# Fills, first maximum pass, unit products and tail order rearranged in a gated cross-attention kernel

**Profile.** The page is one execution under the profiler, slowest core; times in us unless marked ns, Lnnn a source line. Parts: engine busy times, 40 slices in busy tenths (PEclk is TensorE's granted clock), DMA queues, the critical chain, the costliest instruction groups (busy, mean ns, idle before and its releaser), DMA issues.

```text
span 291.6 us, 5597 instructions
## 1 busy us (share of the span) xinstructions
PE 250.4 (86%) x1916; PEld 169.3 (58%) x1916; DVE 194.3 (67%) x478; ACT 169.2 (58%) x364; POOL 115.7 (40%) x154
## 2 busy tenths in 40 slices
PE   2683569999999999999999999969869979999950
PEld 2572456656767667667677656536446855665520
DVE  7656757889797888787877883530320329797476
ACT  2261015766586586576667775645775465666692
POOL 8800710932264064154330510480191599950000
PEclk9998557999999999999999999969999999999995
DMA  5446732422503504303204200000000000000025
GB/s 159 131 143 223 233 84 76 134 88 81 206 15 113 183 25 144 131 8 126 94 4 147 74 4 2 3 2 0 2 0 2 0 0 0 1 2 1 0 83 208
DMA packets 24604, 21.41 MB, mean 73 GB/s; under 512 B 3793, under 2 KB 24529, under 8 KB 24561
## 3 DMA queue, kind: packets, MB, share of 16 engines
q1 hardware_dynamic: 23472, 20.39, 21.0%
q10 hardware_dynamic: 576, 0.52, 0.5%
q0 software_dynamic: 528, 0.14, 0.4%
HBM read 5.97 MB, written 2.10 MB: 28 GB/s over the span
## 4 chain that ended last, share of the span: by engine, by line
PE 76%; SPq 7%; DVE 5%; ACT 5%; issue 3%; DMA 3%; DVEq 1%; ACTq 0%
PE bank L559 17%; PE bank L649 11%; PE bank L589 10%; PE bank L692 9%; PE bank L721 8%; PE bank L553 6%; SPq L310 5%; PE bank L597 5%; PE bank L712 3%; PE bank L670 2%; PE bank L730 2%; DMA q_st<-max_t 2%; ACT probs L1029 1%; DVE k_lo L1270 1%; DVE x L1387 1%
## 5 line engine op out<-in xcount | busy, mean ns | idle before, releaser
L1206 DVE TENSOR_REDUCE neg_max<-bank 128x2 f32<-128x512 f32 x128 | 82.2, 684 | 30.7 <-PE bank L589 30.7
L1029 ACT ACTIVATE probs<-bank 128x512 f32<-128x512 f32 x128 | 69.9, 603 | 23.0 <-PE bank L597 22.9
L589 PE MATMUL bank<-k_st,q_st 63*128 63x256 f32 x256 | 49.1, 328 | 12.1 <-DVE neg_max L1206 8.1
L589 PEld LDWEIGHTS bank<-k_st,q_st 63*128 63x128 f32 x256 | 34.9, 201 | 28.1 <-issue 16.0
L597 PE MATMUL bank<-q_st,k_st 64*128 64x256 f32 x256 | 47.3, 316 | 2.2 <-ACT probs L1029 2.2
L649 PE MATMUL bank<-probs,v_sl 128*32 128x256 f32 x512 | 41.8, 398 | 0.6 <-ACT probs L1029 0.6
L597 PEld LDWEIGHTS bank<-q_st,k_st 64*128 64x128 f32 x256 | 33.4, 191 | 5.6 <-issue 3.0
L449 POOL TENSOR_TENSOR var_eps<-mean_var_all,eps 128x2 f32<-128x2 f32 x8 | 1.6, 196 | 85.5 <-DVE mean_var_all L1247 85.5
L721 PE MATMUL bank<-v_sl,w_sb 128*128 128x512 f32 x48 | 23.7, 616 | 1.9 <-ACT v_sl L947 1.4
L449 POOL TENSOR_TENSOR var_eps<-mean_var,eps 128x2 f32<-128x2 f32 x8 | 1.6, 195 | 49.8 <-DVE mean_var L1230 49.7
L495 POOL TENSOR_SCALAR xr<-x,mean_var_all,rstd_all 128x256 f32<-128x256 f32 x16 | 21.2, 1329 | 0.0
(11 more groups left out here) (188 smaller groups left out, 509.7 us busy)
## 6 DMA issues: line engine op xcount, KB each, us to landing
q_st<-q_hi SPq DMA_DIRECT2D x32, 128.0 KB, 2.1
k_st<-k_hi SPq DMA_DIRECT2D x32, 128.0 KB, 2.1
x_in<-in_x_dram SPq DMA_DIRECT2D x8, 256.0 KB, 2.9
c_in<-in_ctx_dram SPq DMA_DIRECT2D x8, 256.0 KB, 3.2
q_st<-q_lo SPq DMA_DIRECT2D x16, 128.0 KB, 2.1
k_st<-k_lo SPq DMA_DIRECT2D x16, 128.0 KB, 2.1
out_dram<-x SPq DMA_DIRECT2D x8, 256.0 KB, 2.2
q_st<-max_t SPq DMA_DIRECT2D x32, 8.0 KB
```

What stands on the lines that cost most here:

```text
L589: return nc.tensor.matmul(s1_bank[i][:, t * S:(t + 1) * S], q_st[b.ring][rows, j, t * P:(t + 1) * P], k_st[b.ring][rows, j, :], start=True ...
L1029: nc.scalar.activation(probs[:, j % 2, 2 * e_row:2 * e_row + 2, :].rearrange("p i s -> p (i s)"), st_bank[e_row][:, :], ACT.Exp, scale=DK ...
L1206: nc.vector.tensor_reduce(neg_max[:, j // 4, i, j % 4, :], s1_bank[i][:, :].rearrange("p (t s) -> p t s", t=TC), AX.X, ALU.max, negate=Tru ...
```

**Timings so far.**

| what | before |
|---|---|
| time, median of 3 runs | 294.76 us (294.46 to 296.27) |
| profiled execution, its own time | 293.48 us |
| its span | 291.6 us |
| PE / DVE / ACT / POOL busy | 250.4 / 194.3 / 169.2 / 115.7 us |
| PE share of the chain that ended last | 76% |
| PE line of the page, first 10 of 40 slices | 2683569999 |
| PEclk line, first 10 of 40 slices | 9998557999 |

**Task.**

```python
q = proj(layernorm(x), Wq, bq); k = proj(ctx, Wk, bk); v = proj(ctx, Wv, bv)    # 16 heads of 16
p = softmax(einsum('bhqd,bhkd->bhqk', q, k) / sqrt(16))
x = x + tanh(g_xattn) * (einsum('bhqk,bhkd->bhqd', p, v) @ Wo.T + bo)
h = layernorm(x)
gf = sigmoid(gelu(gelu(h.mean(rows) @ gc_w1 + gc_b1) @ gc_w2 + gc_b2) @ gc_w3 + gc_b3)
out = h
for _ in range(3):
    tf = sigmoid(gelu(gelu(gelu(out @ cn_w1 + cn_b1) @ cn_w2 + cn_b2) @ cn_w3 + cn_b3) @ cn_w4 + cn_b4)
    coupling = 0.1 + adaptive_range * (0.7 * gf + 0.3 * tf - 0.5) * 2.0
    out = out + coupling * twist(out)      # twist: [p_r, -p_i, -o_r, o_i] of four quarters
return x + tanh(g_ffn) * out
```

**Patch.** Opening: GpSimd instead of VectorE zeroes the first query stack, and GpSimd's other fills come behind the second normalisation, which GpSimd now does itself. The zero rows of the first three stacks are not stored again by DMA. The context is transposed ahead of the input, 18 transposes of the identity run on TensorE first, the third batch is loaded ahead of the first stacking, and the feed-forward weights behind the first store of maxima. The maximum pass of batch 0 uses four banks in turn, the two of the exponentials too. The key remainder of batch 1 is taken behind the first maxima. End: the second pair is split and multiplied one slot later, in the last step, the third pair's first two products move from the tail into the last step, and products and layers in the tail are in another order.

```diff
 PARTS = 4
+WARM = 18
 MAX_ROWS = (GROUP_ROWS - 5, GROUP_ROWS - 1)
 RING = 3
-STACKED = (16 * 7, 16 * 6)
+STACKED = 16 * 6
 MAX_STORED = 16 * C
...
-    def count_of_ring(self, per):
-        return per * (self.base // RING + 1)
+    def count_stacked(self, o):
+        uses = self.base // RING
+        return STACKED * (uses + 1) + (16 * uses if o == 0 else 0)
...
         sem_of = {n: sem(n) for n in names}
-        x_loaded = [sem(f"x_loaded{u}") for u in range(2)]
+        x_loaded = [sem(f"x_loaded{n}") for n in range(B)]
         c_loaded = [sem(f"c_loaded{u}") for u in range(2)]
...
+        def max_psum(b, j, i):
+            return st_bank[i] if b.base == 0 and j % 2 else s1_bank[i]
         def uv_psum(n):
...
                 sp.dma_start(x_in[:, at.n(), :, :],
-                             x[at.n(), :, :].rearrange("(t p) d -> p t d", p=P)).then_inc(x_loaded[at.u], 16)
+                             x[at.n(), :, :].rearrange("(t p) d -> p t d", p=P)).then_inc(x_loaded[at.base], 16)
                 if at.base >= 2:
...
                         sp.wait_ge(st_ready, at.back(RING).count(16, 16))
-                    sp.wait_ge(zeros_done, 1)
-                    sp.dma_start(q_st[at.ring][MAX_ROWS[0]:P:GROUP_ROWS, :, :].bitcast(FP32), zeros[:, :, :]).then_inc(stacked[at.ring][0], 16)
+                        sp.wait_ge(zeros_done, 1)
+                        sp.dma_start(q_st[at.ring][MAX_ROWS[0]:P:GROUP_ROWS, :, :].bitcast(FP32), zeros[:, :, :]).then_inc(stacked[at.ring][0], 16)
                 sp.wait_ge(q_hi_done, at.count(2, 2))
...
+            load(At(2))
             for n in range(2):
...
                     stack_keys(At(n), (o,))
-                load(At(n + 2))
-            load_params()
+            load(At(3))
...
                     store_max(b, 0)
+                if st.base == 1:
+                    load_params()
...
             pool.wait_ge(half_neg_done, 2)
-            nc.gpsimd.memset(zeros[:, :, :], 0.0).then_inc(zeros_done, 1)
-            nc.gpsimd.memset(q_st[1][:, :, :].bitcast(FP32), 0.0).then_inc(q_zeroed[1], 1)
+            nc.gpsimd.memset(q_st[0][:, :, :].bitcast(FP32), 0.0).then_inc(q_zeroed[0], 1)
...
             def zero_rest():
-                pool.wait_ge(rstd_done, 1)
+                nc.gpsimd.memset(q_st[1][:, :, :].bitcast(FP32), 0.0).then_inc(q_zeroed[1], 1)
                 nc.gpsimd.memset(k_st[1][:, :, :].bitcast(FP32), 1.0).then_inc(k_ones[1], 1)
-                nc.gpsimd.memset(q_st[2][:, :, :].bitcast(FP32), 0.0).then_inc(q_zeroed[2], 1)
-                nc.gpsimd.memset(k_st[2][:, :, :].bitcast(FP32), 1.0).then_inc(k_ones[2], 1)
-                nc.gpsimd.memset(w4_col[:, :], 0.0).then_inc(w4_zeroed, 1)
-                pool.wait_ge(w4_zeroed, 1)
                 nc.gpsimd.memset(v_sl[:, :, :, :, DK:SLOT].rearrange("p u t h e -> p (u t h) e"), 0.0).then_inc(v_zeroed, 1)
...
                 pool.wait_ge(v_ones, 1)
+                nc.gpsimd.memset(q_st[2][:, :, :].bitcast(FP32), 0.0).then_inc(q_zeroed[2], 1)
+                nc.gpsimd.memset(k_st[2][:, :, :].bitcast(FP32), 1.0).then_inc(k_ones[2], 1)
+                nc.gpsimd.memset(zeros[:, :, :], 0.0).then_inc(zeros_done, 1)
+                nc.gpsimd.memset(w4_col[:, :], 0.0).then_inc(w4_zeroed, 1)
+                pool.wait_ge(w4_zeroed, 1)
...
             input_scale(At(0))
+            input_scale(At(1))
+            normalize_input(At(1))
             zero_rest()
-            input_scale(At(1))
             run_steps(step)
...
             def max_product(b, j, i, t):
+                psum = max_psum(b, j, i)
                 rows = slice(i * GROUP_ROWS, (i + 1) * GROUP_ROWS - 1)
-                return nc.tensor.matmul(s1_bank[i][:, t * S:(t + 1) * S],
+                return nc.tensor.matmul(psum[:, t * S:(t + 1) * S],
                                         q_st[b.ring][rows, j, t * P:(t + 1) * P], k_st[b.ring][rows, j, :],
...
-                if b.base > 0 or 2 * j + n >= 2:
+                if b.base > 0:
                     pe.wait_ge(s1_maxed, b.count(16, 2 * j + n - 1))
+                elif j >= 2:
+                    pe.wait_ge(s1_maxed, 2 * j + n - 3)
+                elif j == 1:
+                    pe.wait_ge(w_t_copied, 4)
+                    pe.wait_ge(w_lo_done, 2)
...
                     pe.wait_ge(exp_done, c.count(16, 2 * j + n - 1))
+                else:
+                    pe.wait_ge(s1_maxed, 16)
...
                 if b and j % 4 == 0:
-                    pe.wait_ge(stacked[b.ring][j // 4], b.count_of_ring(STACKED[j // 4]))
+                    pe.wait_ge(stacked[b.ring][j // 4], b.count_stacked(j // 4))
                 if c and j % 4 == 0:
...
                         products(0, j - 2)
-                    if st.base == LAST and j < TP:
-                        products(1, j)
+                    if st.base == LAST and 1 <= j < 1 + TP:
+                        products(1, j - 1)
+                    if st.base == LAST and j >= 6:
+                        products(2, j - 6)
                 if st.base == 2:
...
+            for _ in range(WARM):
+                nc.tensor.transpose(misc[1][:, 0:P], ident[:, :], ident[:, :])
             transpose_weight(0, weight_bank[0])
             transpose_weight(1, weight_bank[1])
+            transpose_context(Step(0), At(0))
             transpose_x(Step(0), At(0))
-            transpose_context(Step(0), At(0))
             pe.wait_ge(w_t_copied, 2)
...
             transpose_state(tail, At(B - 2))
+            products(2, 2)
             transpose_outputs(tail, last, 1)
+            layer1(1)
             layer2(0)
-            layer1(1)
             transpose_normed(tail, last)
-            products(2, 0)
             layer3(0)
...
             layer3(1)
-            for k in range(1, TP):
-                products(2, k)
+            products(2, 3)
+            layer1(2)
             layer4(1)
...
             transposes(misc[0], x2n, x2_tp_ready)
-            layer1(2)
+            layer2(2)
             pe.wait_ge(state_ready, 2 * B)
...
             products(3, 3)
-            for n in range(3, UNITS + 2):
+            layer1(3)
+            layer3(2)
+            layer4(2)
+            layer1(4)
+            layer2(3)
+            for n in range(5, UNITS + 2):
                 if n < UNITS:
...
                     layer2(n - 1)
-                if n - 2 >= 2:
-                    layer3(n - 2)
+                layer3(n - 2)
                 if n < UNITS:
                     layer2(n - 1)
-                if n - 2 >= 2:
-                    layer4(n - 2)
+                layer4(n - 2)
...
                         for o in range(C):
-                            act.wait_ge(stacked[last % RING][o], At(last).count_of_ring(STACKED[o]))
+                            act.wait_ge(stacked[last % RING][o], At(last).count_stacked(o))
                 else:
...
                             copy_uv(0, j - 2)
-                        if j == 7:
+                    if st.base == LAST:
+                        if j == 0:
                             split_hi(1)
-                    if st.base == LAST:
-                        if j < TP:
-                            copy_uv(1, j)
+                        if 1 <= j < 1 + TP:
+                            copy_uv(1, j - 1)
                         if j == 5:
                             split_hi(2)
+                        if j >= 6:
+                            copy_uv(2, j - 6)
                 if st.base == 2:
...
             copy_weight(1, weight_bank[1])
+            copy_context(At(0))
             copy_x_t(At(0))
-            copy_context(At(0))
             split_q(At(0))
...
             copy_state(At(B - 2), misc[bank_of("x2_t")])
+            copy_uv(2, 2)
+            gelu1(1)
             gelu2(0)
-            gelu1(1)
             copy_normed(last)
             gelu3(0)
-            copy_uv(2, 0)
             gelu2(1)
...
             gelu3(1)
-            for k in range(1, TP):
-                copy_uv(2, k)
+            copy_uv(2, 3)
+            gelu1(2)
             tanh_z(1)
...
             split_hi(3)
-            gelu1(2)
+            gelu2(2)
             act.wait_ge(gl_ready, 1)
...
             copy_uv(3, 3)
-            for n in range(3, UNITS + 2):
+            gelu1(3)
+            gelu3(2)
+            tanh_z(2)
+            gelu1(4)
+            gelu2(3)
+            for n in range(5, UNITS + 2):
                 if n < UNITS:
...
                     gelu2(n - 1)
-                if n - 2 >= 2:
-                    gelu3(n - 2)
+                gelu3(n - 2)
                 if n < UNITS:
...
                     scale_residual(2 * (PAIRS - 3) + 1)
-                if n - 2 >= 2:
-                    tanh_z(n - 2)
+                tanh_z(n - 2)
                 if n == UNITS - 1:
...
                     nc.vector.tensor_reduce(neg_max[:, j // 4, i, j % 4, :],
-                                            s1_bank[i][:, :].rearrange("p (t s) -> p t s", t=TC),
```

(19 more changed lines are left out.)

**Predicted.** It took TensorE's waits in the opening and the end as what matters, the middle being TensorE-bound: 294.8 - 8.5 - 5 = 281.3, with a little from the clock 280.8 us; 276.0 to 286.5 in 8 of 10 cases.

**After the run.** Faster: a run takes 4.7% less time than it did.

| what | before | after |
|---|---|---|
| time, median of 4 runs each | 295.51 us (294.46 to 296.69) | 281.66 us (281.07 to 282.16) |
| ratio | | 0.9529, 95% interval 0.948 to 0.9579 |
| span of the profiled execution | 291.6 us | 279.1 us |
| PE / DVE / ACT / POOL busy | 250.4 / 194.3 / 169.2 / 115.7 us | 249.7 / 189.2 / 168.3 / 120.9 us |

The change makes the kernel 4.7% faster. TensorE's busy time is about the same, though 4.1 us of warming transposes are new in it; the time in which it did nothing fell from 41.2 to 29.4 us. The timeline of the opening of the kernel after, against the earlier trace rows: the fill is gone from VectorE, the first normalisation takes 0.74 us, and the maxima of the first half come almost without waits.

The account below looks back on a forecast made before the run.

Parts of the forecast that it names:

- 8.5 us from the opening: Start of the kernel to the two-batch step: 3.5 us from an earlier first maximum plus 5 us after it.
- 5 us from the end: Last two steps and tail: moving the split and filling gaps returns about 5 of 6.0 us of TensorE waits.
- a fraction of a microsecond from the clock: Start of the two-batch step: a higher clock takes the sum from 281.3 to 280.8 us.
- An earlier first maximum: Opening: fill off VectorE and faster first normalisation free 4.3 us; 3.5 counted, as weight transposes and copies then end last.
- the key remainder of the second batch: First maximum pass: the key remainder moved into it adds 0.9 us.
- The maximum pass: Opening: with four banks VectorE runs through eight pairs of maxima, 8 x 1.27 = 10.2 us, without waiting.
- 18.0 us become 13: First maximum to two-batch step: 10.2 maxima, 0.9 key remainder, 0.4 splitting, about 1.5 storing; 5 us less.
- the predicted 11.5: First maximum pass: maxima 10.2 us, key remainder 0.9 and splitting the maxima 0.4, without the store.
- The store: Behind the first maximum pass: storing the maximum rows adds about 1.5 us before the two-batch step.
- The late weights: First two-batch step: late feed-forward weights stall VectorE; part of a slower case, about 297 us, slower by over 1%: 0.02.
- the three waits that the prediction named: TensorE at the end: 2.2 us for split maxima behind a state split, 2.2 for exponentials, 1.6 for last state split.

**Why the prediction was right, and which of its steps were not.**

The prediction said 280.8 us, by 8.5 us from the opening, 5 us from the end and a fraction of a microsecond from the clock. Measured were 281.66 us, with 7.1 us, 5.1 us and 0.3 us in the traces. The range and the direction held. That the number is so close is in part luck: the opening was counted 1.4 us too high, the 5 us of the end came from another make-up, and the medians of the two kernels lie 13.9 us apart where the two profiled executions lie 12.5 apart.

**The main cause.** TensorE had 11.8 us less idle time and its work took 0.7 us less, although the 18 warming transposes put 4.1 us of busy time into it. In the opening the first product of the two-batch step (the first step with maxima of one batch and exponentials of another) comes at 35.13 instead of 42.24 us, 7.1 us earlier. It waits for the later of two things, the landing of the first stored maxima and the end of the first maximum pass. The pass ended at 41.03 us before and ends at 32.52 us after; the store had landed just ahead of 42.24 and lands just ahead of 35.13 us, so in both kernels the store is last. What sets it is the chain from the first projected queries through the sync queue: the queue starts at 11.70 instead of 15.65 us, 3.95 us earlier; from there to the issue of the store it takes 17.29 instead of 21.11 us, 3.8 us less, because the feed-forward weights (2.65 us of issuing), the load of the third batch (1.2) and a transfer of zero rows (0.6) no longer stand between, less 0.7 us by which the rest was issued more slowly; and 0.6 us are lost as the store takes 5.37 instead of 4.79 us to land. With the end as before and only the opening changed the kernel took 286.05 us against 294.81: 8.8 us. The rest, about 5 us by medians, is the end. Of the three transfers taken out of the way only the weights were tried alone.

**An earlier first maximum: sized at 3.5 us, measured 4.9.** The direction and the main cause were right. The first normalisation took 0.74 us where it had taken 3.27 us beside GpSimd's fills. The 1.76 us fill before it was gone, but that gave only 1.1 us, as VectorE then waited 1.11 us for the scale from GpSimd; so it ended 3.63 us earlier. The first product of the maximum pass came at 18.39 instead of 22.46 us, 4.1 us earlier. The other 0.9 us are the key remainder of the second batch, which the prediction counted as a cost of the pass only: before, it kept VectorE busy from 23.45 us, just ahead of the first maximum, and now it comes behind it.

```profile
23.45 0.87 DVE L1252 SCALAR_TENSOR_TENSOR k_lo<-bank,bqk,k_hi 128x256 fp32r<-128x256 f32 x2 [0.73 <-ACT k_hi L939]
```

With the fills alone put back the normalisation took 2.38 us and ended 2.8 us later, and stacking began 3.45 us later. The Trainium skill, page "SBUF — State Buffer", section "Who interferes with whom", says that VectorE and GpSimd share a pair of ports held as an exclusive lock, and that only some VectorE operations ask for it; the 3.27 and 2.38 against 0.74 us of one and the same operation agree. The speed of the query projection moves too: the same eight products took 2.74 us before, 1.97 us after, and 3.50 us with the fills put back, where the granted clock fell to 0.50 although the warming transposes were there. So the transposes alone do not keep the projection fast when TensorE then waits for the normalisation. Their own share was not tried.

**The maximum pass: 5 us credited to four banks, the wrong mechanism.** The step that failed is "18.0 us become 13", from the first maximum to the two-batch step. It is 15.8 us, 2.2 less and not 5. The pass did get shorter, from 16.8 us (24.24 to 41.03) to 13.2 us (19.31 to 32.52), though not the predicted 11.5, as VectorE still waited 1.01 us for TensorE twice, at a granted clock of 0.50. But it is not what ends last. With two banks again the pass ended at 36.08 instead of 32.52 us, and the step started 0.5 us later (two traces of one and the same opening lie 0.9 us apart there). So 3.6 us of pass were worth little, as long as the store lands this late. The prediction did not follow the queue: the maxima to be stored were ready at 26.15 us and the queue came to them at 28.99.

**The store: sized at 1.5 us after the pass, measured 2.6.** The prediction took the store as a fixed term behind the pass. In the kernel before it took 4.79 us to land, beside the pass, and the step came 1.2 us behind the pass. With GpSimd's six gate and bias loads moved one step later the store landed in 2.35 us and the step began at 32.62 us; with the load of the fourth batch put behind the store, and the gate loads left, it began at 32.82. Both are about as early as the pass, which ended at 32.5 us, allows. The two limits, queue and pass, lie within 3 us of each other, so that each part undone alone costs less than its size: the fills 3.45 us at the queue and at the pass but 1.0 at the step, the order of the weights 3.6 at the queue but 1.4 at the step.

**The clock at the two-batch step.** The prediction gave it 0.5 us. The granted clock is 0.50 in both kernels when the step begins, and returns to 1.00 at 40.0 us, 4.9 us into the step, where it took 5.4 us before. From the step to the first unit product it is 128.1 instead of 128.4 us.

**The late weights, the prediction's way to a slower kernel.** They did make VectorE wait, by 0.44 us, and by 1.53 us in another trace of the same opening. With the load of the fourth batch ahead of them it was 3.43 us, and of 2.3 us gained at the step 0.7 us were left in the span.

**The end: 5 of 6.0 us of waits predicted, 5.1 us measured, of another make-up.** TensorE's waits in the last steps and the tail fell by 3.3 us, from 10.4 (2.2 + 2.2 + 1.6 + 1.4 + 1.2 + 0.7 + 0.6 + 0.5) to 7.1 (1.8 + 1.3 + 1.1 + 0.7 + 0.7 + 0.7 + 0.5 + 0.3). Of the three waits that the prediction named (for the split maxima 2.2, the exponentials 2.2, the last state split 1.6 us) the first is gone and 1.3 and 1.1 us are left. The prediction gave back too much of them and left out the clock; the two misses cancel. In the kernel before, the wait of 2.21 us ahead of the last step, 189.7 to 191.9 us, was followed by the lower clock. Granted clock is the last but two of the columns (after start and end, length and the five engines' busy time):

```profile
190.00:191.00 1.00, 0.00 (x0) 0.00 (x0) 1.00 (x2) 1.00 (x3) 1.00 (x2) 1.00 0.00 0
191.00:192.00 1.00, 0.11 (x2) 0.12 (x2) 0.92 (x3) 0.09 (x1) 1.00 (x2) 0.50 0.00 0
...
196.00:197.00 1.00, 1.00 (x10) 0.45 (x3) 0.00 (x0) 0.73 (x2) 0.09 (x1) 0.50 0.00 0
197.00:198.00 1.00, 1.00 (x8) 1.00 (x7) 0.26 (x2) 0.00 (x0) 0.00 (x0) 0.58 0.00 0
198.00:199.00 1.00, 1.00 (x7) 0.84 (x6) 0.42 (x1) 0.71 (x4) 0.00 (x0) 1.00 0.00 0
```

0.50 is 1.2 GHz, 1.00 is 2.4 GHz. The clock was at the lower level from 191.0 to 197.8 us. These pieces of the chain of the kernel before lie in that stretch:

```profile
192.28 2.61 PE bank L692 x6
194.89 0.72 PE bank L597 x4
195.61 1.01 PE bank L649 x8
196.62 1.05 PE bank L670 x4
```

The first three are the same work at the full clock in the kernel after (1.66, 0.43 and 0.57 us), shown next; the four transposes (L670) took 0.59 us later in the kernel before.

```profile
184.89 1.66 PE bank L708 x6
186.54 0.43 PE bank L606 x4
186.98 0.57 PE bank L665 x8
```

That is 0.95 + 0.29 + 0.44 + 0.46 = 2.1 us lost to the lower clock. With the 3.3 us of waits it makes 5.4 us, 0.3 more than the 5.1 us measured. In the kernel after the granted clock is 1.00 in all of the last steps, and no wait there is longer than 0.8 us. By the Trainium skill, page "TensorE: Matmul & The Clock Gate", section "Part 1: The HAM clock gate", the lower clock is the default and activity releases it; the rows agree. With the end as before, the wait of 2.2 us was there and the clock fell again, but came back at 189.0 us after 3.4 us instead of 6.8: the same six products took 1.72 us and not 2.61. That is 0.9 us of the 1.2 by which that profiled execution was less behind the changed kernel in this stretch (3.9 us) than the kernel before (5.1 us).

What stays open: how the 0.77 us of the query projection divide between warming transposes and order, what the zero rows and the load of the third batch are worth each, and how the gate loads in flight delay the store. That they do is seen in the traces alone: with the gate loads moved the four times were 278.42 to 283.96 us, which is too wide to bear it out.

**What to carry to other kernels.**

Where a pass produces something that a DMA must carry to the next step, follow the issuing queue and not only the engines: count what stands ahead of that one transfer and look when its data were ready. A part that lies on one of two nearly equal limits is not worth its own length, so credit only the distance to the next limit. Filling a wait on TensorE can be worth twice its length where the clock falls behind it: here 2.2 us of wait and 2.1 us of slower work.

**What the runs showed of the hardware.**

A pair of stores of 8 KB each took this long to land, from the end of the first one's issue. With GpSimd's six gate and bias loads in flight (one of 128 KB, five of 0.5 KB): 4.79 us in the kernel before, 5.37 us in the changed one, 4.31 us in a second trace of the same opening, at most 4.1 us with the load of the fourth batch behind it (28.75 to 32.82), and 3.12 us behind the feed-forward weights, where the last gate load landed 0.8 us ahead of it. With the gate loads moved away it was 2.35 us, behind a batch load of 512 KB, and with the fills put back, where they had landed by 32.8 us, under 2.9 us. The five loads of feed-forward weights behave alike: from issue to landing they took 2.4 to 2.7 us in the last two kernels and 3.7 to 6.7 us in the six others. So a small transfer on the path can cost more than twice its quiet time by what else is in flight, and here the loads of another queue weighed more than the larger one ahead in its own. Each figure is from one trace.

The sync queue took mostly 0.64 us from one stacking transfer to the next, and now and then more (one took 1.12 us to issue in the changed kernel). 24 of them filled 16.0 us there.
